# A cap of three on the indirect scatters in flight, in a four-layer attention and mixture-of-experts kernel

## What was changed

Scatters get one of three semaphores in turn, by their number n within a stage. Before scatter n is issued, GpSimd waits until scatter n - 3 has landed. Waits for all scatters up to a chunk or block now look at all three semaphores.

```diff
+IN_FLIGHT = 3
...
-        self.scattered = [sem(f"scattered{i}") for i in range(self.NR)]
+        self.scattered = [sem(f"scattered{i}") for i in range(IN_FLIGHT)]
...
-    def scatters(self, c):
-
-        return sum(2 * CHUNKS[i][1] for i in range(c % self.NR, c + 1, self.NR))
+    def chunk_scattered(self, eng, c):
+
+        issued = sum(2 * CHUNKS[i][1] for i in range(c + 1))
+        for lane in range(IN_FLIGHT):
+            eng.wait_ge(self.scattered[lane], 16 * len(range(lane, issued, IN_FLIGHT)))
...
         if c >= self.NR:
-            act.wait_ge(self.scattered[j], 16 * self.scatters(c - self.NR))
+            self.chunk_scattered(act, c - self.NR)
...
         for i in range(nt):
             for k in range(2):
+                n = sum(2 * CHUNKS[a][1] for a in range(c)) + 2 * i + k
+                if n >= IN_FLIGHT:
+                    pool.wait_ge(self.scattered[n % IN_FLIGHT], 16 * (n // IN_FLIGHT))
                 pool.indirect_dma_start(out=self.rows_dram, out_offset=bass.IndirectOffsetOnAxis(ap=self.pos[j][:, i, k:k + 1], axis=0),
-                                        in_=self.row[j][:, i, :], in_offset=None).then_inc(self.scattered[j], 16)
+                                        in_=self.row[j][:, i, :], in_offset=None).then_inc(self.scattered[n % IN_FLIGHT], 16)
...
                 if b >= NY:
-                    dve.wait_ge(sent[j], 16 * S * (b // NY))
+                    for lane in range(IN_FLIGHT):
+                        dve.wait_ge(sent[lane], 16 * len(range(lane, S * (b - NY + 1), IN_FLIGHT)))
...
                 for t in range(S):
+                    n = S * b + t
+                    if n >= IN_FLIGHT:
+                        pool.wait_ge(sent[n % IN_FLIGHT], 16 * (n // IN_FLIGHT))
                     pool.indirect_dma_start(out=y_dram, out_offset=bass.IndirectOffsetOnAxis(ap=to[j][:, t:t + 1], axis=0),
                                             in_=yr[j][:, t, :], in_offset=None, bounds_check=2 * TOKENS - 1,
-                                            oob_is_err=False).then_inc(sent[j], 16)
+                                            oob_is_err=False).then_inc(sent[n % IN_FLIGHT], 16)
```

More of the change, by code:

```diff
@@ L2041, in weigh @@
         if c >= self.NR:
-            dve.wait_ge(self.scattered[j], 16 * self.scatters(c - self.NR))
+            self.chunk_scattered(dve, c - self.NR)
         dve.reciprocal(row[:, 0:nt, C + 2], self.den[:, 0:nt]).then_inc(self.g0_done, 1)
@@ L2110, in scatter @@
             for k in range(2):
+                n = sum(2 * CHUNKS[a][1] for a in range(c)) + 2 * i + k
+                if n >= IN_FLIGHT:
+                    pool.wait_ge(self.scattered[n % IN_FLIGHT], 16 * (n // IN_FLIGHT))
                 pool.indirect_dma_start(out=self.rows_dram, out_offset=bass.IndirectOffsetOnAxis(ap=self.pos[j][:, i, k:k + 1], axis=0),
-                                        in_=self.row[j][:, i, :], in_offset=None).then_inc(self.scattered[j], 16)
+                                        in_=self.row[j][:, i, :], in_offset=None).then_inc(self.scattered[n % IN_FLIGHT], 16)
     def all_sent(self, eng):
-        for j in range(self.NR):
-            eng.wait_ge(self.scattered[j], 16 * self.scatters(max(c for c in range(len(CHUNKS)) if c % self.NR == j)))
+        self.chunk_scattered(eng, len(CHUNKS) - 1)
 def sorting_steps(groups_done):
@@ L2523, in blocks_phase @@
         second_done, gate_half, gate_done, to_done = sem("second"), sem("gate_half"), sem("gate"), sem("to")
-        sent = [sem(f"sent{i}") for i in range(NY)]
+        sent = [sem(f"sent{i}") for i in range(IN_FLIGHT)]
         block = ctx.enter_context(nc.Block())
@@ L2706, in _ @@
                 for t in range(S):
+                    n = S * b + t
+                    if n >= IN_FLIGHT:
+                        pool.wait_ge(sent[n % IN_FLIGHT], 16 * (n // IN_FLIGHT))
                     pool.indirect_dma_start(out=y_dram, out_offset=bass.IndirectOffsetOnAxis(ap=to[j][:, t:t + 1], axis=0),
                                             in_=yr[j][:, t, :], in_offset=None, bounds_check=2 * TOKENS - 1,
-                                            oob_is_err=False).then_inc(sent[j], 16)
-            for j in range(NY):
-                pool.wait_ge(sent[j], 16 * S * len(range(j, NBLK, NY)))
+                                            oob_is_err=False).then_inc(sent[n % IN_FLIGHT], 16)
+            for lane in range(IN_FLIGHT):
+                pool.wait_ge(sent[lane], 16 * len(range(lane, S * NBLK, IN_FLIGHT)))
 def combine_phase(nc, sh, kind, y_dram, loads):
```

## The computation

```python
x = _L0_conv_ref(...)                      # window attention
x = _L1_conv_ref(...)                      # attention over an image
t = _to_tokens(x)                          # 256 x 49 = 12544 tokens of 128
t = t + _L2_attn_ref(_ln_t(t))
t = t + _L2_ffn_ref(_ln_t(t), ...)         # 8 experts, hidden 192, top 2
t = t + _L3_attn_ref(_ln_t(t), ...)        # attention at strides 1, 2, 4
t = t + _L3_ffn_ref(_ln_t(t), ...)         # 8 experts, hidden 512, top 2
x = _from_tokens(t, x)
# an expert layer: scores = t @ Wg + bg; two best, softmax weights;
# out = sum over the two of weight * (gelu(t @ W1[e] + b1[e]) @ W2[e] + b2[e])
```

## Baseline

| what | value |
|---|---|
| median of three runs | 2672.12 us (2671.33 to 2674.32) |
| profiled execution: time, span | 2660.06 us, 2658.3 us |
| busy share of the span: PE, DVE, ACT, POOL | 70%, 63%, 52%, 53% |
| L2707 scatters to `expert_out`: count, busy | 448, 471.6 us |
| L2111 scatters to `expert_rows`: count, busy | 392, 379.9 us |
| first expert stage, 1045 to 1460 us: PE, POOL busy, DMA share | 287.09 us, 256.56 us, 0.54 |
| second dispatch stage, 1980 to 2200 us: PE, POOL busy, DMA share | 46.47 us, 124.60 us, 0.17 |
| second expert stage, 2200 to 2610 us: PE, POOL busy, DMA share | 384.82 us, 251.17 us, 0.69 |

### One profiled run, no edit

How to read it: one execution, slowest core, us unless ns; L and a number is a source line. 1 busy time by engine, 2 the same in 40 slices (tenths; PEclk the granted TensorE clock), 3 DMA queues, 4 the chain that set the end, 5 groups by cost and what they waited for, 6 DMA issues and landing times. The chain is left out here.

```text
span 2658.3 us, 53972 instructions
## 1 busy us (share of the span) xinstructions
PE 1861.7 (70%) x16558; PEld 1287.1 (48%) x16558; DVE 1664.1 (63%) x4817; ACT 1391.2 (52%) x3021; POOL 1403.9 (53%) x1509
## 2 busy tenths in 40 slices
PE   7999989985565532767774788888222218999993
PEld 4555546754443432545553355555222206777772
DVE  5888877755454433555554688886443436877773
ACT  5777765645433322444440689896321216777760
POOL 4555540002434453656666377666466554765565
PEclk9999989998776755898885899997555558999995
DMA  5000000002101113555555000000531126777757
GB/s 113 2 0 0 0 1 1 0 16 80 50 26 33 35 41 102 158 148 154 159 146 197 1 2 0 0 0 2 158 119 47 41 72 218 226 232 235 224 179 290
DMA packets 169794, 233.10 MB, mean 88 GB/s; under 512 B 60032, under 2 KB 131957, under 8 KB 162190
## 3 DMA queue, kind: packets, MB, share of 16 engines
q1 hardware_dynamic: 142446, 172.32, 21.8%
q0 software_dynamic: 26880, 52.27, 5.8%
q10 hardware_dynamic: 288, 6.42, 0.6%
HBM read 155.37 MB, written 79.23 MB: 88 GB/s over the span
## 5 line engine op out<-in xcount | busy, mean ns | idle before, releaser
L2707 POOL DMA_INDIRECT expert_out<-moe_yr,moe_to x448 | 471.6, 1053 | 324.2 <-DVE moe_yr L2686 200.4
L2111 POOL DMA_INDIRECT expert_rows<-d_row,d_pos x392 | 379.9, 969 | 393.8 <-issue 179.0
L2622 ACT ACTIVATE moe_ah<-moe_hps,moe_w 128x512 f32<-128x512 f32 (+1 forms) x336 | 229.5, 683 | 243.4 <-PE moe_hps L2572 189.2
L2663 DVE TENSOR_TENSOR moe_hl<-moe_ah,moe_hh 128x512 fp32r<-128x512 f32 (+1 forms) x336 | 233.7, 698 | 156.8 <-ACT moe_hh L2627 110.9
L2570 PE MATMUL moe_hps<-moe_xh,moe_w 128*128 128x512 f32 (+1 forms) x336 | 141.2, 420 | 45.7 <-DMA moe_w<-moe_split 34.7
L550 POOL TENSOR_TENSOR window_pr<-window_pr,window_rc 113x392 f32<-113x392 f32 x128 | 108.9, 851 | 106.9 <-DVE window_rc L494 106.9
L2582 PE MATMUL moe_yps<-moe_hh,moe_w 128*128 128x512 f32 (+1 forms) x336 | 152.2, 453 | 1.1 <-issue 0.9
L1857 PE MATMUL d_small<-d_wgc,X 128*128 128x8 f32 x392 | 79.4, 331 | 101.2 <-DVE d_at L2053 80.3
L2558 PE MATMUL moe_xps<-ident,moe_xb 128*128 128x128 f32 x448 | 76.4, 297 | 102.0 <-DMA moe_xb<-expert_rows 99.6
L2583 PE MATMUL moe_yps<-moe_hl,moe_w 128*128 128x512 f32 (+1 forms) x336 | 138.5, 412 | 0.0
L2584 PE MATMUL moe_yps<-moe_hh,moe_w 128*128 128x512 f32 (+1 forms) x336 | 137.9, 411 | 0.0
(11 more groups left out here) (267 smaller groups left out, 5429.2 us busy)
## 6 DMA issues: line engine op xcount, KB each, us to landing
moe_w<-moe_split SPq DMA_DIRECT2D x56, 1026.5 KB
moe_xb<-expert_rows SPq DMA_DIRECT2D x112, 264.0 KB
moe_w<-moe_split SPq DMA_DIRECT2D x56, 449.5 KB
c_yy<-expert_out SPq DMA_DIRECT2D x28, 448.0 KB
final_yy<-expert_out SPq DMA_DIRECT2D x28, 448.0 KB
expert_out<-moe_yr,moe_to POOLq DMA_INDIRECT x448
X<-in_x SPq DMA_DIRECT2D x32, 196.0 KB
expert_rows<-d_row,d_pos POOLq DMA_INDIRECT x392
```

Of the source, the lines that this page charges most:

```text
L2111: pool.indirect_dma_start(out=self.rows_dram, out_offset=bass.IndirectOffsetOnAxis(ap=self.pos[j][:, i, k:k + 1], axis=0), in_=self.row[j] ...
L2622: act.activation(ah[n % NH][0:P, :], hps[n % 3][0:P, :], func, bias=bias(b, k)[0:P]).then_inc(h_done, 1)
L2663: dve.tensor_tensor(hl[n % NH][0:P, :], ah[n % NH][0:P, :], hh[n % NH][0:P, :].bitcast(F32), ALU.subtract).then_inc(hl_done, 1)
L2707: pool.indirect_dma_start(out=y_dram, out_offset=bass.IndirectOffsetOnAxis(ap=to[j][:, t:t + 1], axis=0), in_=yr[j][:, t, :], in_offset=No ...
```

## Measured

New time over old: 1.0249, so slower.

The changed kernel takes 2737.52 us (median of ten runs, 2718.48 to 2750.99), the kernel before 2672.13 us (ten runs): 65 us more, ratio 1.0249 with a 95% interval of 1.0219 to 1.0279. It is slower.

The account below looks back on a forecast made before the run. The prediction took GpSimd's own pace to bound back-to-back scatters and TensorE the second expert stage. It added 4 us (196 x 0.33 x 0.06, second dispatch stage) to 2672 us, giving 2676 us, range 2664 to 2708 us.

Parts of the forecast that it names:

- How long a scatter takes to land: First expert stage: landing and wake-up 3.38 us; landing plus restart 3.4 to 3.6 us, just inside 3.78 us.
- "Small delays are absorbed": Second expert stage: four scatters a block leave GpSimd idle 1.11 us between blocks, so small delays cost nothing.
- the stage is bound by TensorE: Second expert stage: TensorE, not the scatters, sets its time; no added time was forecast there.
- The exposed stage: Second dispatch stage: 196 scatters at 1.26 us fill most of it; a third pushed by 0.06 us cost 4 us.
- The strongest way to a slower time: Second dispatch stage: landing and restart reach 4.5 us, spacing becomes 1.5 us, adding 47 us, giving 2719 us.
- The added waits themselves: GpSimd's wait before scatters, and three semaphores in place of one for DVE and ACT: no cost of their own in the sum.

## Review

### Why the prediction was wrong

The main cause of the 65 us: in the second expert stage, where weights of 1 MB a block are loaded, a scatter held by the cap started 6.44 us (median) after the one three back, while the stage needs four scatters every 6.87 us (TensorE's work for a block). Three in flight can keep that pace only if the wait is shorter than 3 x 6.87 / 4 = 5.15 us. With the cap in that stage alone the kernel took 2725.9 us, 56 us more than before (8.57 us of it at a longer drain, below); with a cap of four, which allows 4 x 6.87 / 4 = 6.87 us, it took 2666.4 us, no more than before. Of the 83.7 us between the two profiled executions 54.3 are this, 17 are the drain and 11.6 the second dispatch stage.

- **How long a scatter takes to land.** The prediction read 3.38 us off one wait of DVE in the first expert stage and put landing and restart at 3.4 to 3.6 us, inside the 3.78 us that three scatters take anyway. That one wait was too small a sample: the kernel before has nine such waits there, of 3.08 to 4.10 us, and with the cap 33 of that stage's 224 scatters were held and started 4.78 us (median) after the one three back. Its scatters still took only 350.4 us from first to last, in place of 349.2 us (349.2 to 358.7 us in the four profiles without a cap there). For the second expert stage the prediction granted slower transfers but had no landing from it, and put no number on them.
- **"Small delays are absorbed" in the second expert stage.** This is the step that failed. The prediction set a GpSimd idle time of 1.11 us a block against a delay that it didn't size. Single delays are absorbed: without the weight loads 8 scatters of that stage were held for 5.2 us in all, and the stage's scatters took no longer. But a cap turns the landing time into a rate. At 6.44 us for three, a block's four scatters need 8.6 us, 1.7 us more than the 6.87 us that the stage has for them. That is more than the 1.11 us of idle time, so the lag adds up until all three result buffers are in use. Then DVE is held (35 times, 80.6 us), and TensorE's matmuls wait for DVE's operand (26 times, 35.2 us; before, never). That the stage is bound by TensorE was right for the kernel before, and no protection. In the first expert stage, where TensorE's matmuls waited 70 us for loads of rows and weights in the kernel before (the first block's wait left out), DVE was held 62.5 us with the cap, and the scatters took 1.2 us longer. That this slack is why the cap cost so little there was not tested.
- **The exposed stage.** The prediction took the second dispatch stage to be the only one at risk and gave it 4 us. With the cap in the dispatch stages alone the kernel took 5.6 us more (interval about 0 to 12 us). The mechanism fits: with the cap everywhere, all 12 held scatters of this stage stand where it loads and splits weights; that those loads stretch the landings was tested in the second expert stage alone. The size was low, as the stage itself grew by 11.6 and 10.8 us in the two profiles, through 12 and 15 held scatters and not a third of 196. It is the small part of the loss.
- **The strongest way to a slower time** was landings that stretch under traffic, which is what happened; it was put into the second dispatch stage (47 us there), not where the traffic is heaviest. The 2719 us that it gave lay above the range, which ended at 2708 us.
- **The added waits themselves** were taken to cost nothing. The cap of four, with as many waits, bears that out for the time between scatters.
- **Not foreseen:** GpSimd's drain at the end of an expert stage took 9.28 us with the cap of three in place of 0.70 us, 17 us in the two stages of the profiled execution. The cap of three brings it, as it is 0.70 us in every expert stage without a cap; why it does is open.

That weight traffic is what stretches the landings was tested: without the weight loads of that stage, and with the cap of three, a landing held 8 scatters in place of 70, and the stage's scatters took 379.3 us in place of 434.7 us. How a DMA engine shares its time between the two queues no run here shows. The Trainium skill states in "DMA: Bandwidth & Descriptors", section "Queues, rings and completion order", that each DMA engine takes the queues that have work for it in turn, a packet at a time. The trace agrees in so far as the cap holds 8 scatters in place of 70 once the queue that carries the weights carries only rows and biases.

### What to carry to other kernels

A cap on transfers in flight is a rate: with k in flight and m transfers needed in every period T, the time from one issue to the next on the same semaphore must on average stay below k x T / m. Measure that time in each stage that the cap touches, at that stage's own DMA load, or bound it; one landing time from a quieter stage isn't enough, and slack between bursts doesn't help against a rate that is too low. Here one more in flight made the difference between 65 us lost and nothing lost.

### What the runs showed of the hardware that was not expected

- The time from a scatter's issue to the issue that its landing released differs by stage. With the cap of three it was 6.44 us in the second expert stage (median of 70 held, up to 8.41 us; DMA share 0.60), 5.95 us in the second dispatch stage (12 held, in a stretch with a share of 0.52) and 4.78 us in the first expert stage (33 held, up to 6.91 us; share 0.50). Shares of 0.52 and 0.50 thus go with 5.95 and 4.78 us. The weight loads of the second expert stage are 1026.5 KB a block, those of the first 449.5 KB. Which property of the loads matters was not tried.
- GpSimd's drain after the last scatter of an expert stage had one of three fixed durations: 702 ns in all seven stages without a cap, 9277 ns in all five with a cap of three, 376 ns in both with a cap of four; the first two stayed the same without weight traffic. It starts 2.3 us after the last scatter, behind the wait for all landings. What it does in that time no run here shows.
- The second expert stage takes the same 406.6 us when its weight traffic is removed: a DMA share of 0.69 had not been a limit.
